# A selective-scan layer on one core: one ring of four PSUM banks, an accumulating transfer for softplus, and ten pooled products for eight

## The edit

Before, the spread B had two PSUM banks and the product or decay two others. Now all of them take turns in one ring of four banks. The two halves of softplus are added by one transfer over all four blocks, issued by GpSimd, in place of four additions on GpSimd. The pooled steps are ten, at other places. The decay of a pooled step is made one step earlier, and the spread is made one step ahead in place of two.

```diff
-    POOLED = (2, 4, 6, 8, 10, 15, 17, 19)
+    POOLED = (2, 4, 7, 9, 12, 18, 20, 23, 25, 28)
+    SLOTS = 4
+    USES = [(k, role) for k in range(STEPS) for role in ((0, 1) if k in POOLED else ("spread", 0, 1))]
+    def slot(p, k, role):
+        return (p * len(USES) + USES.index((k, role))) % SLOTS
+    def used_last_by(k, role):
+        at = USES.index((k, role)) - SLOTS
+        return (0 if at >= 0 else -1,) + USES[at]
...
-    DT_STEPS = (25, 26, 27, 28, 29, 30, 31, 31)
+    DT_STEPS = (25, 27, 28, 29, 30)
-    SPREAD_AHEAD = 2
+    SPREAD_AHEAD = 1
...
-        p_b, p_x = m.ps("b", [P, 2, T]), m.ps("x", [P, 2, T])
+        p_q = m.ps("q", [P, SLOTS, T])
...
+        def wait_slot(eng, c, k, role):
+            back, k0, role0 = used_last_by(k, role)
+            if back and isinstance(c, int) and c == 0:
+                return
+            c0 = c + back
+            if role0 == "spread":
+                eng.wait_ge(s_bu, c0 * (2 * OWNED) + (owned(0, k0) * 2 + 2))
+            else:
+                eng.wait_ge(s_scan, c0 * (2 * STEPS) + (k0 * 2 + role0 + 3))
...
             def spread(c, p, k):
-                pe.wait_ge(s_bu, c * (2 * OWNED) + (i * 2 + 2))
-                nc.tensor.matmul(p_b[:, i % 2, :], pick_sb[:, n, :], parts[:, p, :], start=True, stop=True).then_inc(s_bb, 1)
+                wait_slot(pe, c, k, "spread")
+                nc.tensor.matmul(p_q[:, slot(p, k, "spread"), :], pick_sb[:, n, :], parts[:, p, :], start=True, stop=True).then_inc(s_bb, 1)
...
             def decay_to_psum(c, p, k):
-                    act.wait_ge(s_scan, K * 2 + (j + 1))
-                    nc.scalar.activation(p_x[:, j, :], dt[:, p, cb, :], ACT.Exp,
+                    wait_slot(act, c, k, j)
+                    nc.scalar.activation(p_q[:, slot(p, k, j), :], dt[:, p, cb, :], ACT.Exp,
             def decay(c, p, k):
-                    act.wait_ge(s_dt, c * IB + (2 if k == 0 else 4))
+                    act.wait_ge(s_dt, c * 16 + 16)
...
             def body(c, p, half, first, last):
-                    if k in POOLED:
-                        decay_to_psum(c, p, k)
                     (carry_on)
+                    if k + 1 in POOLED:
+                        decay_to_psum(c, p, k + 1)
...
             def times_b(c, p, k):                       # VectorE
-                    dve.wait_ge(s_scan, K * 2 + (j + 1))
-                    nc.vector.tensor_tensor(p_x[:, j, :], du[:, p, 2 * q + j, :], p_b[:, owned(0, k) % 2, :], ALU.mult).then_inc(s_bu, 1)
+                    wait_slot(dve, c, k, j)
+                    nc.vector.tensor_tensor(p_q[:, slot(p, k, j), :], du[:, p, 2 * q + j, :], p_q[:, slot(p, k, "spread"), :],
+                                            ALU.mult).then_inc(s_bu, 1)
...
             def dt_step(c, par, i):                     # GpSimd
-                cb = i // 2
-                if i % 2 == 0:
+                if i == 0:
                     pool.wait_ge(s_softplus, c + 1)
-                    nc.gpsimd.tensor_tensor(dt[:, par, cb, :], dt[:, par, cb, :], sp_e[:, cb, :], ALU.add).then_inc(s_dt, 1)
+                    pool.sem_inc(s_passed, 1)
+                    nc.gpsimd.dma_start(dt[:, par, :, :].rearrange("p a n -> p (a n)"), sp_e[:, :, :].rearrange("p a n -> p (a n)"),
+                                        accum_op=ALU.add).then_inc(s_dt, 16)
                 else:
-                    pool.wait_ge(s_dt, c * IB + (cb + 1))
+                    cb = i - 1
+                    pool.wait_ge(s_dt, c * 16 + 16)
                     nc.gpsimd.tensor_tensor(du[:, par, cb, :], dt[:, par, cb, :], u[:, par, cb, :], ALU.mult).then_inc(s_du, 1)
```

More of the change, by code:

```diff
@@ L850, in mamba @@
         s_silu, s_parts, s_hi, s_softplus = m.sem("silu"), m.sem("parts"), m.sem("hi"), m.sem("softplus")
-        s_tail, s_keep, s_sp1 = m.sem("tail"), m.sem("keep"), m.sem("softplus_exp")
+        s_keep, s_sp1 = m.sem("keep_or_tail"), m.sem("softplus_exp")
         s_dt, s_du = m.sem("dt"), m.sem("du")
@@ L857, in mamba @@
         s_bu, s_scan, s_carry, s_hc, s_ys = m.sem("bu"), m.sem("scanned"), m.sem("carried"), m.sem("hc"), m.sem("y_added")
-        s_yev = m.sem("y_gated")
+        s_yev, s_passed = m.sem("y_gated"), m.sem("pool_passed")
         block = ctx.enter_context(nc.Block())
@@ L1027, in spread @@
                     return
-                i = owned(0, k)
                 n = k % NS
@@ L1120, in empty @@
                     if cb == 0 and c is not None:
-                        act.wait_ge(s_dt, c * IB + IB)
+                        act.wait_ge(s_dt, c * 16 + 16)
                     nc.scalar.activation(dt[:, pn, cb, :], w, ACT.Relu, bias=bdt_sb[:, cb:cb + 1])
@@ L1146, in tail @@
                 nc.scalar.activation(hs[:, :, 0:TAPS - 1], hs[:, :, T:T + TAPS - 1], ACT.Copy,
-                                     scale=keep_now[:, pn:pn + 1]).then_inc(s_tail, 1)
-                act.wait_ge(s_tail, c + 1)
+                                     scale=keep_now[:, pn:pn + 1]).then_inc(s_keep, 1)
+                act.wait_ge(s_keep, c * 2 + 2)
             def silu_u(c, pn):
@@ L1167, in decay_to_psum @@
             def decay_to_psum(c, p, k):
-                K = c * STEPS + k
                 for j in range(2):
                     cb = 2 * (k // NS) + j
-                    act.wait_ge(s_scan, K * 2 + (j + 1))
-                    nc.scalar.activation(p_x[:, j, :], dt[:, p, cb, :], ACT.Exp,
+                    wait_slot(act, c, k, j)
+                    nc.scalar.activation(p_q[:, slot(p, k, j), :], dt[:, p, cb, :], ACT.Exp,
                                          scale=a_sb[:, cb * NS + k % NS:cb * NS + k % NS + 1]).then_inc(s_dx, 1)
             def decay(c, p, k):
+                K = c * STEPS + k
+                if k % NS == 0:
+                    act.wait_ge(s_dt, c * 16 + 16)
                 if k in POOLED:
                     return
-                K = c * STEPS + k
-                if k % NS == 0:
-                    act.wait_ge(s_dt, c * IB + (2 if k == 0 else 4))
                 at_least(act, s_scan, K * 2 + -4)
@@ L1209, in body @@
                 nc.scalar.copy(keep_now[:, 1 - p:2 - p], keep_sb[:, bass.ds(c + 1, 1)]).then_inc(s_keep, 1)
-                act.wait_ge(s_keep, c + 1)
+                act.wait_ge(s_keep, c * 2 + 1)
                 for k in range(STEPS):
-                    if k in POOLED:
-                        decay_to_psum(c, p, k)
                     if k >= CARRY_LAG:
@@ L1267, in _ @@
             dve.wait_ge(s_taps, IB * TAPS + 5 + IB)
-            dve.sem_inc(s_bu, 4)
             dve.sem_inc(s_scan, 2)
@@ L1273, in times_b @@
             def times_b(c, p, k):
+                if k % NS == 0:
+                    dve.wait_ge(s_du, c * IB + (2 if k == 0 else 4))
                 if k in POOLED:
                     return
-                K = c * STEPS + k
-                if k % NS == 0:
-                    dve.wait_ge(s_du, c * IB + (2 if k == 0 else 4))
                 q = k // NS
@@ L1293, in scan @@
                         dve.wait_ge(s_dx, c * (2 * len(POOLED)) + (i * 2 + j + 1))
-                        nc.vector.tensor_tensor_scan(h[:, k % 4, j, :], p_x[:, j, :], bu[:, i % 2, j, :], carry[:, p, k, j:j + 1],
+                        nc.vector.tensor_tensor_scan(h[:, k % 4, j, :], p_q[:, slot(p, k, j), :], bu[:, i % 2, j, :], carry[:, p, k, j:j + 1],
                                                      ALU.mult, ALU.add).then_inc(s_scan, 1)
@@ L1298, in scan @@
                 for j in range(2):
-                    dve.wait_ge(s_bu, c * (2 * OWNED) + (i * 2 + j + 5))
+                    dve.wait_ge(s_bu, c * (2 * OWNED) + (i * 2 + j + 1))
                     dve.wait_ge(s_da, c * (2 * OWNED) + (i * 2 + j + 1))
-                    nc.vector.tensor_tensor_scan(h[:, k % 4, j, :], da[:, k % 4, j, :], p_x[:, j, :], carry[:, p, k, j:j + 1],
+                    nc.vector.tensor_tensor_scan(h[:, k % 4, j, :], da[:, k % 4, j, :], p_q[:, slot(p, k, j), :], carry[:, p, k, j:j + 1],
                                                  ALU.mult, ALU.add).then_inc(s_scan, 1)
```

## The computation

```python
hs = silu(conv(hs) + conv_b)                    # called u in the kernel
dt_r, Bm, Cm = split(hs @ W_x.T, [R, R + N])    # N = 16 states
dt = softplus(dt_r @ W_dt.T + b_dt)
A = -exp(A_log)
def step(state, (dt_t, B_t, C_t, u_t)):
    dA = exp(dt_t[:, :, None] * A)
    state = dA * state + dt_t[:, :, None] * B_t[:, None, :] * u_t[:, :, None]
    y = einsum('bin,bn->bi', state, C_t)
```

## Where the time went without the edit

| What | us |
|---|---|
| median of three runs | 9733.18 |
| the profiled execution's own time | 9732.94 |
| its span in the profile | 9730.9 |
| TensorE matmuls busy | 8660.8 (89%) |
| VectorE busy | 7602.7 (78%) |
| GpSimd busy | 6833.2 (70%) |
| ScalarE busy | 5680.4 (58%) |

### Its profile

One profiled execution on the slowest core, in us unless ns is written; L12 is line 12 of the kernel. 1 busy time (PEld: TensorE's weight loads), 2 busy tenths in 40 slices (PEclk: granted clock), 3 DMA queues, 4 the chain that ended last, 5 costly groups with the idle time before them and its releaser, 6 DMA issues. The chain is left out here.

```text
span 9730.9 us, 147107 instructions
## 1 busy us (share of the span) xinstructions
PE 8660.8 (89%) x39146; PEld 5459.7 (56%) x39250; DVE 7602.7 (78%) x8838; ACT 5680.4 (58%) x10464; POOL 6833.2 (70%) x3380
## 2 busy tenths in 40 slices
PE   8999998978988998888898989888889889988778
PEld 2774676645555555555555555555555555555557
DVE  7005201249999999999999999999999999999955
ACT  1222122346667776667676676766667766677653
POOL 0000000139999999999999999999999999999941
PEclk9999999988899888989888898888988988898899
DMA  0000001433333333333333333333333333333342
GB/s 25 13 13 26 9 13 46 139 97 104 105 105 107 105 103 104 107 105 105 105 102 105 106 106 104 105 103 106 105 107 104 104 104 107 105 105 106 96 145 69
DMA packets 582831, 884.33 MB, mean 91 GB/s; under 512 B 57204, under 2 KB 242520, under 8 KB 580968
## 3 DMA queue, kind: packets, MB, share of 16 engines
q1 hardware_dynamic: 582039, 874.93, 29.0%
HBM read 778.24 MB, written 96.47 MB: 90 GB/s over the span
## 5 line engine op out<-in xcount | busy, mean ns | idle before, releaser
L1351 POOL TENSOR_TENSOR mm_hc<-mm_h,mm_c 128x1024 f32<-128x1024 f32 x2048 | 4808.6, 2364 | 543.1 <-DVE mm_h L1301 505.6
L1301 DVE TENSOR_TENSOR_SCAN mm_h<-mm_da,mm_carry,mm_p_x 128x512 f32<-128x512 f32 x3072 | 3755.1, 1264 | 0.0
L1052 PE MATMUL mm_p_y<-mm_ident,mm_hc 128*128 128x128 f32 x16384 | 2514.4, 304 | 120.9 <-POOL mm_hc L1351 69.2
L1052 PEld LDWEIGHTS mm_p_y<-mm_ident,mm_hc 128*128 128x128 f32 x16384 | 2064.2, 156 | 707.7 <-issue 566.0
L1283 DVE TENSOR_TENSOR mm_p_x<-mm_du,mm_p_b 128x512 f32<-128x512 f32 x3072 | 1947.2, 679 | 137.0 <-issue 69.9
L1185 ACT ACTIVATE mm_da<-mm_dt,mm_a 128x512 f32<-128x512 f32 x3072 | 2043.5, 715 | 12.6 <-POOL mm_dt L1332 2.6
L1294 DVE TENSOR_TENSOR_SCAN mm_h<-mm_p_x,mm_carry,mm_bu 128x512 f32<-128x512 f32 x1024 | 1253.0, 1265 | 261.8 <-POOL mm_bu L1342 149.7
L1342 POOL TENSOR_TENSOR mm_bu<-mm_du,mm_b 128x1024 f32<-128x1024 f32 x512 | 1210.7, 2365 | 2.1 <-DMA mm_b<-bc 1.8
L1173 ACT ACTIVATE mm_p_x<-mm_dt,mm_a 128x512 f32<-128x512 f32 x1024 | 703.3, 691 | 801.8 <-DVE mm_h L1301 801.8
L1033 PE MATMUL mm_p_b<-mm_parts,mm_pick 48*128 48x512 bf16 x1536 | 658.8, 429 | 493.4 <-DVE mm_p_x L1283 492.1
L1191 ACT ACTIVATE mm_carry<-mm_h,mm_keep_now 128x2 f32<-128x2 f32 x2047 | 590.3, 288 | 762.5 <-DVE mm_h L1301 607.6
(11 more groups left out here) (232 smaller groups left out, 9600.7 us busy)
## 6 DMA issues: line engine op xcount, KB each, us to landing
mm_c<-bc SPq DMA_DIRECT2D x2048, 256.0 KB, 3.2
mm_b<-bc SPq DMA_DIRECT2D x512, 256.0 KB, 3.5
xn<-fc_xn SPq DMA_DIRECT2D x256, 128.0 KB, 2.1
mm_xn<-xn SPq DMA_DIRECT2D x64, 512.0 KB, 4.5
mix<-mm_out SPq DMA_DIRECT2D x128, 256.0 KB, 3.4
co_xo<-mix SPq DMA_DIRECT2D x128, 256.0 KB, 2.8
at_xT<-in_xT SPq DMA_DIRECT2D x4, 2048.0 KB, 10.5
at_xnow<-in_x SPq DMA_DIRECT2D x16, 512.0 KB, 4.5
```

The source lines that it names most:

```text
L1052: mm = nc.tensor.matmul(y_block(tb, j), hc[:, k % HB, j, tb * P:(tb + 1) * P], ident_sb[:, :], is_transpose=True, start=False, stop=(k % N ...
L1301: nc.vector.tensor_tensor_scan(h[:, k % 4, j, :], da[:, k % 4, j, :], p_x[:, j, :], carry[:, p, k, j:j + 1], ALU.mult, ALU.add).then_inc(s ...
L1351: nc.gpsimd.tensor_tensor(hc[:, k % HB, :, :], h[:, k % 4, :, :], c_sb[:, k % CRING:k % CRING + 1, :].broadcast_to([P, 2, T]), ALU.mult).t ...
```

## Forecast, written ahead of the run

VectorE was to set the scan stage's pace, GpSimd nearly as full: 107.5 and 108 us per chunk, plus about 1, gives 109.2 for 111.9; 2.7 less over 63 chunks takes 170 off 9733: 9560 us, range 9380 to 9760.

## Measured

Run time went down by 1.6%.

The changed kernel takes 9576.92 us (median of four runs, 9573.12 to 9583.75) against 9729.51 us for the kernel before on the same chip: a ratio of 0.9843, 95% interval 0.9826 to 0.9861. That is 153 us or 1.6% less. The profiled execution took 9573.12 us; its span is 9571.1 us.

A forecast was written before the change was run, and what follows sets the result against it.

The forecast's parts named there:

- The four products: Scan stage, VectorE: two more pooled states take four products off it, 634 to 679 ns each, 2.6 us per chunk.
- The term that failed: VectorE ahead of the pooled scans: wider spacing and earlier exponentials return some 2 of 4.1 us idle per chunk.
- one spread ahead and the two engines' fullness together: Scan stage: two engines nearly equally full, and one spread of B ahead in place of two, add about 1 us.
- The term of GpSimd: GpSimd per chunk: work unchanged near 103 us, transfer issue 1 us, idle about 4 us for its landing: 108 us.
- VectorE's own sum: Scan stage: by VectorE alone a chunk would take about 107.5 us.
- what it was counted for: GpSimd: the transfer removes four additions of 1.27 us, against two added products of 2.36 us; work stays near 103 us.
- The way to the other side: Transfer beside C broadcasts takes 14 us or more, GpSimd waits 9: chunk 113.5, kernel 9830 us; chance of slower 0.17.

## Review

### Why the prediction was right in its total, and which of its terms were off

The forecast was 9560 us with a range of 9380 to 9760; 9577 us were measured. A chunk was to take 109.2 us and took 109.1.

**The main cause.** VectorE sets the pace of the scan stage, and it has four products fewer in each of 64 chunks. Its busy time fell by 142.6 us and the kernel by 153 us. With the eight pooled states put back at their old places, and ring, earlier decays and transfer kept, the kernel took 9752 us: 175 us more than the changed kernel, with 161.8 us more of busy time on VectorE. There ring and transfer made the kernel no faster (9752 against 9730 us). Ten states, in turn, do not pay without the earlier decays: with each decay made in its own step the kernel took 9942 us. Without the transfer they pay less: with the additions back on GpSimd it took 9643 us. TensorE, busy for 90% of the profiled run, does not set the pace: with the additions back on GpSimd it was busy for 168 us less, at a higher granted clock (0.929 against 0.902), and the kernel was 66 us slower.

**The four products were sized a little high.** The forecast gave 2.6 us per chunk for them, from the time that their group was busy. VectorE's busy time fell by 142.6 / 64 = 2.2 us per chunk. The records of neighbouring instructions overlap: the scans behind a pair of products start 1.18 us after the pair, 0.59 us for each product.

**VectorE's busy and idle time, run by run.** The table has VectorE's busy time over the run (part 1 of the page) and the idle time ahead of its four groups of the stage (products, both kinds of scan, gate). The differences are to the changed kernel; the last column is that of the profiled spans.

| kernel | busy us | idle us | busy + idle, difference | span, difference |
|---|---|---|---|---|
| before | 7602.7 | 403.3 | +159.0 | +159.8 |
| changed | 7460.1 | 386.9 | 0 | 0 |
| eight pooled states | 7621.9 | 403.4 | +178.3 | +178.5 |
| additions on GpSimd | 7458.4 | 446.0 | +57.4 | +58.3 |
| banks of their own, late decay | 7460.7 | 803.3 | +417.0 | +416.3 |
| ring, late decay | 7465.2 | 766.4 | +384.6 | +388.0 |
| own banks, states moved | 7459.4 | 611.1 | +223.5 | +228.1 |
| transfer one step earlier | 7454.4 | 406.3 | +13.7 | +16.1 |

The two last columns agree within 5 us, and nearly must: VectorE works in order and is busy or idle at any moment. So the table says where the time went and proves no cause; the causes come from the runs in which one thing was put back. What it does show is that, but for the kernels with eight pooled states, VectorE's work was the same within 11 us, and that all the rest is idle time.

**The term that failed: some 2 us per chunk back from VectorE's waits.** The forecast said that better spaced pooled states and earlier decays would return 2 us of the 4.1 us that VectorE waited ahead of the pooled scans. They returned (261.8 - 164.3) / 64 = 1.5 us, and idle time ahead of the products that the profile puts down to nothing, which the forecast had not counted, returned (69.9 - 10.6) / 64 = 0.9 us. But in all, VectorE's idle time fell by 0.3 us per chunk only, as it now waits for the spread of B 115.2 us, or 1.8 us per chunk; with two banks for the spread, two steps ahead, no wait for TensorE stood in its row. The spread is now made one step ahead, and it was late because TensorE came to it late: ahead of none of the spreads that VectorE waited for does the profile show TensorE idle, and the 27 longest waits, 65.2 us in all, came behind work at the lower granted clock, 0.50, where eight additions into y took 1.97 us for 1.04 us at 1.00. The lead matters: with eight pooled states the changed kernel made as many spreads as the kernel before, took as long within 22 us, and had 153.4 us of this wait where the kernel before had none. TensorE's room seems to matter too: with the decays made late, and the same ring and the same lead, the wait was 7.0 us, in a kernel 365 us longer. The forecast had one spread ahead and the two engines' fullness together at 1 us.

**The term of GpSimd was too large.** It was to issue in 1 us, wait 4 us for a landing after 8 to 10 us, and so reach 108 us per chunk. The issue took 0.84 us, the landing 7.8 us and the wait 2.4 us (156.3 us over the run). From 2300 to 8900 us GpSimd was busy for 6244.9 of 6600 us, which is 103.2 us of a chunk of 109.1 us, the issue included; with the wait that makes 105.6 us for the forecast 108. The rest of GpSimd's chunk was in the main waiting for scans, 194.7 us over the run or 3.0 us per chunk, while VectorE waited for GpSimd's du*B 103.6 us, so that neither engine ran free of the other. VectorE's own sum was forecast at 107.5 us (its terms, 111.9 less 2.6 less 2, give 107.3) and came to 109.1 us (111.6 less 2.2 less 0.3). The forecast took the longer of the two sums, GpSimd's, and added 1 us. One sum too high by 2.4 us and one too low by 1.6 us thus gave 109.2 us: that the total agrees so closely is luck.

**What the forecast did not see: how much hangs on the earlier decay.** It counted it among the things that return 2 us. In fact the ten pooled states at these places do not pay without it. With the decay made in its own step, all else kept, the kernel took 9942 us, 2.2% slower than before the change, and VectorE waited 572.8 us for ScalarE instead of 59.6 us. At state 25 the decay stood behind the Ln of step 24 and two table loads, and this one wait, 63 times over 5 us, made up 381.6 of the 572.8 us. A decay can be made ahead of its step only if a bank is free before the scan of the step before has ended; with two banks for products and decays there is none, with a ring of four there is. The ring's gain is thus mostly the earlier decay: without it the ring, with the spread one step ahead, was 50 us faster than banks of their own with the spread two steps ahead.

**The transfer did what it was counted for.** With the additions back on GpSimd the kernel took 9643 us: 66 us of the gain need the transfer, and GpSimd, fuller by 257 us over the run without it, delivers du*B late (VectorE waits for it 236.8 us, against 103.6 us).

**The way to the other side did not come.** It was a transfer of 14 us or more; the 64 transfers took 7.1 to 8.9 us, with a median of 7.8 us.

### What to carry to other kernels

When work moves off the engine that paces a stage, its share of the busy time is the gain only if none of its waits grows. Take its busy time from the engine's total, not from the sum of its groups, whose records overlap; list its idle time group by group, and check each producer's place in its own engine's order. A product that is needed at a step must not stand there behind a long instruction or a wait of its producer; give it a free buffer one step earlier, and look first at what happens just before each new place. When a buffer is shared to allow that, ask what loses its lead: here the spread of B did, behind a nearly full TensorE, and the wait for it (115.2 us) took back most of what shorter waits elsewhere had won.

### What the runs showed of the hardware

An accumulating transfer of 1 MB from SBUF to SBUF, issued by GpSimd, took 0.84 us of GpSimd and landed in 7.8 us (median of 64), in a stage whose windows show 120 to 123 GB/s in all; each of the four additions that it replaced took 1.27 us.

TensorE's eight additions of 128x128 into y took 1.04 us where the granted clock was 1.00 (2.4 GHz) and 1.97 us where it was 0.50 (1.2 GHz).

On ScalarE each change between Exp and Ln and back cost two table loads, 1.28 us each, and the instruction behind a load began with its end (5085.86 + 1.28 = 5087.14, and the Ln began at 5087.15). The Trainium skill, page "ScalarE: Activation LUTs", section "What ACT_TABLE_LOAD costs", gives 1283 ns for the load, and the trace agrees. The page adds a drain of about 1380 ns for each switch. No such gap stands in this trace: in front of the first load the engine's instruction ended at 5085.83 and the load began at 5085.86.

With the transfer one step earlier the recorded lengths of GpSimd's instructions rose from 2.36 to 2.67 us behind it, while the distance from start to start was 2.31 us (5044.53 to 5046.85 to 5049.16), as in the changed kernel (5029.57 to 5031.90 to 5034.19). The rate of these instructions is read from their starts and not from their recorded lengths.
